# The gate threshold three pairs of jobs earlier, and GpSimd's gate scalings spread behind VectorE's sums

## The diff under test

TensorE's sum of the gate weights moves from job 16 to job 10, ahead of the value-output product of job 10. VectorE computes the threshold before its fourth sum of probabilities, not before the fifth. GpSimd still scales four quarters with the same operation, but its second quarter waits until VectorE has finished the fourth sum, and its fourth quarter until the sixth is finished.

```diff
 SIGNS_AT = [23, 26, 29]
+SCALE_AFTER = {1: 4, 3: 6}
...
                 weigh(j // 8, j % 8 // 2)
-                if j == 16:
+                if j == 10:
                     sum_weights(0)
                 if j and j % 8 == 0:
                     denominators(j // 8 - 1)
...
             for n in range(2 * KC - 1):
-                if n == 4:
+                if n == 3:
                     thresholds(0)
                 if n and n % 2 == 0:
                     normalise_heads(n // 2 - 1)
...
             pool.wait_ge(sems["gate_threshold"], 1)
             for quarter in range(4):
+                if quarter in SCALE_AFTER:
+                    pool.wait_ge(sems["high_sum"], SCALE_AFTER[quarter])
                 cols = slice(F * quarter, F * (quarter + 1))
                 pool.tensor_scalar(wst[:, cols], wst[:, cols], wthr[:, 0:1], MAGIC, ALU.mult, ALU.add
                                    ).then_inc(sems["scaled"], 1)
```

## The program it belongs to

```python
# self-attention, 16 heads of 32, 8 key heads
scores = jnp.einsum('bhsd,bhtd->bhst', q, k_e) * inv_sqrt_d + final_mask   # all blocks are selected or masked
probs = jax.nn.softmax(scores, axis=-1)
out = jnp.einsum('bhst,bhtd->bhsd', probs, v_e)
...
# feed-forward: ternary weights
def weight_quant(w):
    scale = jnp.clip(jnp.mean(jnp.abs(w)), EPS)
    q = jnp.clip(jnp.round(w / scale), -1.0, 1.0) * scale
gate = h_bitlinear(hidden_states, w_gate)      # w_gate is 2048 x 512
```

## Baseline

| | us |
|---|---|
| time, median of 3 | 312.37 (312.16 to 313.6) |
| span of the profiled execution, slowest core (5) | 323.4, granted clock 0.895 |
| span of core 0 in the same execution | 305.7, granted clock 0.983 |
| TensorE busy, core 5 | 302.0 (93%) |
| VectorE busy | 242.5 (75%) |
| ScalarE busy | 165.1 (51%) |
| GpSimd busy | 111.6 (34%) |
| GpSimd scaling the gate matrix, 4 quarters | 11.9 |

### Its profile

How to read it: one execution, slowest core, us unless ns; L and a number is a source line. 1 busy time by engine, 2 the same in 40 slices (tenths; PEclk the granted TensorE clock), 3 DMA queues, 4 the chain that set the end, 5 groups by cost and what they waited for, 6 DMA issues and landing times.

```text
span 323.4 us, 5150 instructions; the slowest of 8 cores (305.7 to 323.4 us)
## 1 busy us (share of the span) xinstructions
PE 302.0 (93%) x2032; PEld 223.2 (69%) x2032; DVE 242.5 (75%) x360; ACT 165.1 (51%) x207; POOL 111.6 (34%) x101
## 2 busy tenths in 40 slices
PE   6999999999999999699999999898999999797986
PEld 6888988884433333134489998777879999696554
DVE  3598677789755969723546899898976769999993
ACT  1631211212689759486837641453466753577562
POOL 2279000001010039102615795405000575665600
PEclk9798888888888888678888999999999999999999
DMA  6998999569973012776000060440000000000002
GB/s 171 299 302 145 191 235 223 155 178 295 354 233 88 0 66 77 218 227 244 15 2 3 30 229 2 130 132 0 0 3 0 3 2 2 2 0 2 32 3 97
DMA packets 14168, 35.50 MB, mean 110 GB/s; under 512 B 1760, under 2 KB 2656, under 8 KB 12864
## 3 DMA queue, kind: packets, MB, share of 16 engines
q1 hardware_dynamic: 13488, 34.05, 37.7%
q0 software_dynamic: 656, 1.11, 1.2%
HBM read 29.07 MB, written 1.05 MB: 93 GB/s over the span
## 4 chain that ended last, share of the span: by engine, by line
PE 37%; DVE 14%; POOL 3%; ACT 3%; issue 2%; DVEq 0%; ACTq 0%
PE ps L697 7%; PE ps L568 5%; PE ps L599 3%; PE ps L709 3%; PE ps L584 3%; DVE f2s L1459 2%; PE ps L559 2%; PE ps L593 1%; PE ps L592 1%; PE ps L594 1%; PE ps L542 1%; POOL ex L1723 1%; PE ps L737 1%; PE ps L635 1%; PE ps L634 1%
## 5 line engine op out<-in xcount | busy, mean ns | idle before, releaser
L1260 DVE TENSOR_REDUCE negmax<-ps 128x2 f32<-128x1024 f32 x32 | 38.3, 1222 | 7.9 <-PE ps L511 7.8
L957 ACT ACTIVATE pt<-ps 128x1024 f32<-128x1024 f32 x32 | 31.2, 1023 | 12.4 <-PE ps L529 12.3
L529 PEld LDWEIGHTS ps<-qs,ks 98*128 98x128 f32 x64 | 12.8, 227 | 20.6 <-ACT pt L957 14.3
L511 PE MATMUL ps<-ks,qs 96*128 96x512 f32 x64 | 26.3, 497 | 0.0
L529 PE MATMUL ps<-qs,ks 98*128 98x512 f32 x64 | 23.3, 486 | 1.7 <-ACT pt L957 0.9
L1689 POOL DMA_DIRECT2D qs<-rows x4 | 2.3, 588 | 60.9 <-ACT rows L948 60.9
L542 PE MATMUL ps<-pt,vw 128*32 128x512 f32 x128 | 20.8, 729 | 0.0
L1004 ACT ACTIVATE sgate<-sg 128x512 f32<-128x512 f32 x16 | 10.0, 628 | 19.4 <-DVE sg L1409 19.3
L697 PE MATMUL ps<-fqT,up_w 128*128 128x128 bf16 x256 | 16.9, 219 | 3.0 <-DVE hid L1420 3.0
L1698 POOL TENSOR_SCALAR wst<-wst,wthr 128x2048 f32<-128x2048 f32 x4 | 11.9, 2977 | 21.8 <-DVE wthr L1216 21.8
L709 PE MATMUL ps<-had_sb,hid 128*128 128x128 f32 x128 | 17.8, 282 | 1.1 <-ACT hx L1011 1.1
(11 more groups left out here) (202 smaller groups left out, 812.8 us busy)
## 6 DMA issues: line engine op xcount, KB each, us to landing
wox_sb<-in_wox SPq DMA_DIRECT2D x8, 512.0 KB, 10.5
wst<-in_gateT SPq DMA_DIRECT2D x4, 1024.0 KB, 14.8
wst<-in_upT SPq DMA_DIRECT2D x4, 1024.0 KB, 7.4
wst<-in_downT SPq DMA_DIRECT2D x4, 1024.0 KB, 6.6
qs<-parts SPq DMA_DIRECT2D x24, 128.0 KB, 7.3
wuqT_sb<-in_wuqT SPq DMA_DIRECT2D x2, 768.0 KB, 13.6
ks<-parts SPq DMA_DIRECT2D x12, 128.0 KB, 9.4
xcur<-in_x SPq DMA_DIRECT2D x4, 256.0 KB, 4.7
```

Of the source, the lines that this page charges most:

```text
L511: mm = pe.matmul(ps[:, b0 + u, :], qs[0:96, h + u, t * P:(t + 1) * P], ks[0:96, h // 2, :], start=True, stop=True)
L529: mm = pe.matmul(ps[:, b0 + u, :], ks[0:98, pair, kt * P:(kt + 1) * P], qs[0:98, 2 * pair + u, :], start=True, stop=True)
L957: act.activation(pt[j % 8][:, :], ps[:, b0:b0 + 2, :].rearrange("p b q -> p (b q)"), ACT.Exp, scale=SELF_SCALE).then_inc(sems["probs"], 1)
L1260: dve.tensor_reduce(negmax[:, t, h:h + 2], ps[:, b0:b0 + 2, :], AX.X, ALU.max, negate=True).then_inc(sems["smax"], 1)
```

## Timing with the edit

Faster: a run takes 0.59% less time than it did.

The changed kernel takes 0.9941 of the time of before, with a 95% interval of 0.9914 to 0.9967: about 1.8 us less. The medians of 21 runs each, all runs counted, are 309.67 us after and 312.16 us before. Disturbed runs are left out of the ratio and not of these medians. In the profiled execution after the change the cores' spans lie between 303.5 and 310.6 us at granted clocks of 0.977 to 0.989. Cores 0 and 1 of the profile before had 0.983 and 0.978, so they are what it can be compared with.

The account below looks back on a forecast made before the run. TensorE was taken to set the self-attention loop's pace, with one hole: 5.2 us back, 2.1 us paid and about 1 us not passed on leave about 2.1 us, giving 310.2 us, range 307.8 to 312.4 us.

Parts of the forecast that it names:

- Old hole of 3.67 us closes: TensorE's idle time before the third head group's denominators, waiting for VectorE's sum of probabilities, shrinks from 3.67 us to nearly nothing.
- The 1.57 us of slow matmuls behind the hole: After the idle time before the third denominators, eight matmuls took 1.74 not 1.06 us, four score matmuls 2.08 not 1.19 us.
- 5.2 us back: Attention loop, third head group: gain from 3.67 us of TensorE idle time plus 0.68 and 0.89 us of slow matmuls.
- 2.1 us paid at the second denominators: Threshold operations (0.5 us) and a shared quarter (1.5 us) delay VectorE's copy, so TensorE starts these denominators some 2.1 us later.
- About 1 us not passed on: Attention loop: about 1 us of the gain is lost because ScalarE's exponentials and VectorE's seventh sum then end last.
- Everything behind moves along: Everything behind the attention loop is bound by TensorE and should move with it.
- The strongest way to the other side: New hole of about 1.6 us drops TensorE's clock, costs another 1.6 us or more, old hole partly stays: 313.5 us.
- The sum of 2.1 us: Whole kernel: the gain remaining from 5.2 us back, 2.1 us paid and about 1 us not passed on.

## Review

### Why the prediction was right, and where a term was off

The main cause of the measured outcome: GpSimd's scalings of the gate matrix no longer fall on VectorE's fifth and sixth sums of probabilities, so TensorE no longer stands idle 3.65 to 3.67 us ahead of the third denominators. The gain is less than that because one quarter now falls on the fourth sum, and because on half the cores TensorE's clock still fell there. With the scalings' work taken away the attention loop, from the first group's denominators to the output projection, took 32.8 us against 37.3 us before and 34.6 to 36.2 us after. GpSimd's two waits alone, with the threshold where it was, took it to 35.1 us on six cores and 35.7 us on two, in the mean no longer than the whole change (35.2 against 35.4 us).

- **Old hole of 3.67 us closes.** Right. It was closed on all eight cores, and with only the waits, which take one quarter off the sixth sum, it shrank to 2.13 us: about 1.5 us for each quarter, the size the prediction had read from 3.86 against 2.36 us.
- **The 1.57 us of slow matmuls behind the hole come back with it (part of "5.2 us back").** This term missed. The prediction took the slow clock for a consequence of the hole. After the change, with no hole there, the granted clock was 0.66 in those microseconds on core 0, and four of eight cores lost 1.4 to 1.6 us (36.06 to 36.23 against 34.63 us). With a hole of 2.13 us left by the waits alone, six of eight cores kept full speed. So the term came in on about half of the cores, not on all. It was also too large: in that run the two cores with slow matmuls behind the hole took 0.6 us longer over the loop than the other six, not 1.57 us. The rest of the term was not lost there.
- **2.1 us paid at the second denominators.** Right: 1.89 us (11.97 to 13.86 us). The copy out of bank 1 ended 1.97 us later, the wait for the bank of the sum of weights was 0.63 us, and the hole 1.16 us where 1.6 us was forecast. With the first quarter also kept off the fourth sum the hole was gone and the loop 1.36 us shorter: that was its price. The rest is the wait for the bank: with no hole left, the second denominators still started 0.55 us later than before.
- **About 1 us not passed on, because ScalarE's exponentials and VectorE's seventh sum end last.** The size is near, 5.2 - 1.9 - 1.9 = 1.4 us in the mean of the cores, but by luck in part, as it is made of two things: 5.2 - 1.89 - 2.83 = 0.5 us on core 1, where ScalarE's exponentials ended last (TensorE waits 0.48 us), and 5.2 - 1.89 - 1.40 = 1.9 us on core 0, most of it the slow clock. The seventh sum cost 0.38 us there, as TensorE's idle time ahead of the fourth denominators.
- **Everything behind moves along.** Right within 0.5 us on seven cores: 173.0 us from the output projection to the end before, 172.9 to 173.5 us after. Core 5 took 174.2 us, since ScalarE waited 2.6 us for the rotary weights. With the first quarter also kept off the fourth sum, the loop was 1.36 us shorter, but this wait rose to as much as 3.3 us, the part behind the loop grew to 173.5 to 176.7 us, and nothing was gained in all; with the load of the Hadamard matrix issued earlier besides, the part behind was 173.0 us again and the kernel took 0.9852 of before.
- **The strongest way to the other side, that the new hole drops the clock.** It did not: the matmuls behind the new hole took 1.06 and 1.20 us.

The sum of 2.1 us met 1.8 us measured. The hole, its cause and the new price were right; that the sum came so near is luck in part, since the two deviations (a smaller price at the fourth sum, slow matmuls on half of the cores) went in opposite directions.

### What to carry to other kernels

When an engine beside the critical path is moved in time, list what it will now run beside: the gain is the overlap taken off the operation that is waited for, less the overlap laid on another, and each is read from the same operation with and without its neighbour. Where a shortened stretch does not show in the total, look at the first wait for a load behind it; a transfer that nobody needs yet may be the one in the way. Time lost to a low clock behind a hole should not be booked as if it were part of the hole: here it stayed on four of eight cores when the hole had gone.

### What the runs showed of the hardware

**GpSimd's scaling and VectorE's sums ran one after the other, not side by side.** A quarter alone takes about 1.97 us. Issued at 104.24 us, 0.2 us after VectorE had begun two sums back to back, it took 3.94 us. The two sums kept their 2.36 us; the next pair, begun at 106.52 us, took 3.86 us, and the longest single one of these 2.73 instead of 1.22 us. Copies, transposes and the division were not slowed. The Trainium skill, in SBUF — State Buffer, section "SBUF: two separate sides", says that a VectorE instruction with two inputs in SBUF and a GpSimd instruction that reads SBUF contend for a shared port pair, that the one that starts first has it for the whole instruction, and that the other "fully blocks". The traces agree: the sums, both inputs in SBUF, are delayed by 1.0 to 1.7 us a pair (3.32 to 4.04 us where 2.35 to 2.36 us is usual), at most the 1.97 us of one quarter, and operations with one input in PSUM by nothing. The traces also show that the second of two back-to-back sums was not held up by a GpSimd instruction issued while the first ran.

**The clock fell without a long hole.** TensorE's granted clock fell on cores 0, 4, 5 and 7 after the change, with nearly the same idle times before it (1.07 to 1.09 and 0.18 to 0.19 us, waiting for ScalarE) as on cores 1, 2, 3 and 6 (1.06 to 1.07 and 0.18 us), where it did not. What decides between the two was not found. With the scalings' work cut the slow matmuls came on no core; of the eight cores they came on one with the fourth sum freed, on one with the threshold alone, on two with the waits alone, and on three with the Hadamard load earlier. The two comparable cores of before, with a hole of 3.65 us or more, both had them. Whether a hole of that size makes the fall more likely stays open.
